# Bias tables prepared a stage earlier, closing products as transpositions, and centring moved to GpSimd in a vision tower

### What is the reference?

```python
def _layernorm(x, axis=-1, eps=1e-05):
    m = jnp.mean(x, axis=axis, keepdims=True)
    v = jnp.var(x, axis=axis, keepdims=True)
    return (x - m) / jnp.sqrt(v + eps)

# involution: 9 taps per position, computed from the input
wdyn = jnp.einsum('ok,bkhw->bohw', conv2_w, y) + conv2_b[None, :, None, None]
out = jnp.einsum('bckhw,bkhw->bchw', patches, wdyn)

# first attention: softmax(QK/sqrt(d) + bias) V, the bias a function of the distance alone
for n, T in enumerate(NUM_SCALES):          # (24.0, 720.0)
    bias = bias + beta[n] * jnp.cos(two_pi * absdiff / T)

h = _L0_tok_ref(x, ...)                                   # involution
h = h + _L0_attn_ref(_layernorm(h, axis=-1), ...)
h = h + _L0_ffn_ref(_layernorm(h, axis=-1), ...)          # shared and routed experts
h = h + _L1_attn_ref(_layernorm(h, axis=-1), ...)         # linear attention
h = h + _L1_ffn_ref(_layernorm(h, axis=-1), ...)          # attention and experts
```

### What was edited?

Three things change. The loads of the tables and GpSimd's preparation move into the involution stage, the loads ahead of those of the shifts and rows, the preparation ahead of GpSimd's products; the spreading product and its copy come one per group of the normalisation, after the group's turns and its copy. In the three normalisations with a mean, GpSimd makes the centred rows. The closing products of the experts are `transpose` calls in place of products with the identity.

```diff
-def involution_stage(nc, t, H):
+def involution_stage(nc, t, H, following):
...
+                following.load_tables(sp)
                 sp.dma_start(taps[S:S + 1, :, :], t["conv2_b"]).then_inc(shifts_in, 16)
                 sp.dma_start(tap_shifts[:, :, :], t["tap_shifts"]).then_inc(shifts_in, 16)
                 sp.dma_start(shifts[:, :, :], t["shifts"]).then_inc(shifts_in, 16)
                 for q in range(CH):
                     sp.dma_start(x[:, q, :, :], t["x_rows"][:, q, :, :]).then_inc(rows_in[q], 16)
+                following.load_rest(sp)
...
             @block.gpsimd
             def _(pool):
+                following.prepare(pool)
                 pool.wait_ge(mid_ready, 1)
...
-            if setup is not None:
-                block.gpsimd(setup.prepare)
+
+            if centred:
+                @block.gpsimd
+                def _(pool):
+                    for g in range(NG):
+                        pool.wait_ge(mean_ready, g + 1)
+                        pool.tensor_tensor(xc[:, g, :, :, :], rows(H, g), wide(0, g % 2), ALU.add).then_inc(xc_ready, 1)
...
                         if centred:
+                            if g >= 2:
+                                dve.wait_ge(xc_ready, g - 1)
                             dve.tensor_reduce(stat(0, k), rows(H, g), AX.X, ALU.add).then_inc(v_step, 1)
                             dve.wait_ge(v_step, n + 1)
                             dve.tensor_scalar(st[:, 0, k, :], st[:, 0, k, :], -1.0 / C, None,
-                                              ALU.mult).then_inc(v_step, 1)
-                            dve.wait_ge(v_step, n + 2)
-                            n += 2
-                            dve.tensor_tensor(xc[:, g, :, :, :], rows(H, g), wide(0, k), ALU.add).then_inc(xc_ready, 1)
+                                              ALU.mult).then_inc(mean_ready, 1)
+                            n += 1
...
-                    if g == 2 and setup is not None:
-                        setup.keep(act)
+                    if 0 < g <= NG and setup is not None:
+                        setup.keep(act, g - 1)
...
-                    if g == 1 and setup is not None:
-                        setup.spread_out(pe)
+                    if setup is not None:
+                        setup.spread_out(pe, g)
...
-    def spread_out(self, pe):
-
-        pe.wait_ge(self.spread_step, 1)
-        for i, bank in enumerate(self.spread_banks):
-            pe.matmul(bank[:, 0:self.QUARTER], self.spread_p[:, :], self.spread_k[:, i * self.QUARTER:(i + 1) * self.QUARTER],
-                      start=True, stop=True).then_inc(self.spread_mm, 1)
+    def spread_out(self, pe, i):
+
+        pe.matmul(self.spread_banks[i][:, 0:self.QUARTER], self.spread_p[:, :],
+                  self.spread_k[:, i * self.QUARTER:(i + 1) * self.QUARTER], start=True, stop=True).then_inc(self.spread_mm, 1)
...
                         for s in range(SUB):
-                            mm = pe.matmul(fin_ps[:, s * P:(s + 1) * P], o_sb[:, s * P:(s + 1) * P], ident[:, :],
-                                           start=True, stop=True)
+                            mm = pe.transpose(fin_ps[:, s * P:(s + 1) * P], o_sb[:, s * P:(s + 1) * P], ident[:, :])
...
-        involution_stage(nc, t, H)
         with ExitStack() as c2:
+            given = Attention0Setup(nc, c2, t)
+            involution_stage(nc, t, H, given)
             XT = c2.enter_context(nc.sbuf_tensor("XT", [B * C, N], F32))
-            given = Attention0Setup(nc, c2, t)
-            norm_stage(nc, "ln1_", H, XT, ident, True, 1e-5, paired=True, load=given.load, setup=given)
+            norm_stage(nc, "ln1_", H, XT, ident, True, 1e-5, paired=True, setup=given)
```

More of the change, by code:

```diff
@@ L268, in norm_stage @@
         xn_ready, transposed, xt_ready = sem("xn_ready"), sem("transposed"), sem("xt_ready")
-        var_ready, xc_ready = sem("var_ready"), sem("xc_ready")
+        var_ready, xc_ready, mean_ready = sem("var_ready"), sem("xc_ready"), sem("mean_ready")
         def rows(x, g):
@@ L429, in banks, with load_tables @@
         self.spread_banks = [ctx.enter_context(nc.psum_tensor(f"at0_spread_ps{i}", [P, QB], F32)) for i in range(4)]
-    def load(self, sp):
-        t, half = self.t, lambda a: slice(a * C, (a + 1) * C)
+    def load_tables(self, sp):
+        t = self.t
         sp.dma_start(self.beta4[:, :], t["at0_beta4"]).then_inc(self.spread_in, 16)
@@ L438, in load, with load_rest @@
         sp.dma_start(self.table[:, :], t["at0_table"]).then_inc(self.table_in, 16)
+    def load_rest(self, sp):
+        t, half = self.t, lambda a: slice(a * C, (a + 1) * C)
         for a in range(2):
@@ L472, in prepare, with keep @@
         pool.memset(self.QB_rows[:, :], 0.0).then_inc(self.rows_zero, 1)
-    def spread_out(self, pe):
-        pe.wait_ge(self.spread_step, 1)
-        for i, bank in enumerate(self.spread_banks):
-            pe.matmul(bank[:, 0:self.QUARTER], self.spread_p[:, :], self.spread_k[:, i * self.QUARTER:(i + 1) * self.QUARTER],
-                      start=True, stop=True).then_inc(self.spread_mm, 1)
[L481 to L487, removed]
+    def spread_out(self, pe, i):
+        pe.matmul(self.spread_banks[i][:, 0:self.QUARTER], self.spread_p[:, :],
+                  self.spread_k[:, i * self.QUARTER:(i + 1) * self.QUARTER], start=True, stop=True).then_inc(self.spread_mm, 1)
+    def keep(self, act, i):
+        act.wait_ge(self.spread_mm, i + 1)
+        act.activation(self.spread[:, i * self.QUARTER:(i + 1) * self.QUARTER], self.spread_banks[i][:, 0:self.QUARTER],
+                       ACT.Copy).then_inc(self.spread_ready, 1)
 def attention0_stage(nc, H, XT, identb, given):
```

### Where does the old version spend its time?

The page is one execution under the profiler, slowest core; times in us unless marked ns, Lnnn a source line. Parts: engine busy times, 40 slices in busy tenths (PEclk is TensorE's granted clock), DMA queues, the critical chain, the costliest instruction groups (busy, mean ns, idle before and its releaser), DMA issues. The chain is left out here.

```text
span 2707.7 us, 36084 instructions
## 1 busy us (share of the span) xinstructions
PE 2463.1 (91%) x13916; PEld 966.1 (36%) x13916; DVE 1709.6 (63%) x2871; ACT 1286.9 (48%) x1505; POOL 908.5 (34%) x752
## 2 busy tenths in 40 slices
PE   7589999999999689997868899999999998769998
PEld 3233333333333243332655433333333332243232
DVE  6655454544545346556665689998888883048887
ACT  1323333333333355554334676666666666643332
POOL 5347777777778500000348820000000000100000
PEclk9689999999999789999877999999999999969999
DMA  2000000000000113332000000000000000035554
GB/s 70 18 1 1 1 1 1 1 1 1 1 1 1 27 64 125 126 116 83 9 3 2 1 2 1 1 1 1 1 1 1 1 2 1 1 90 173 170 171 143
DMA packets 34858, 95.65 MB, mean 35 GB/s; under 512 B 8736, under 2 KB 12773, under 8 KB 34381
## 3 DMA queue, kind: packets, MB, share of 16 engines
q1 hardware_dynamic: 34688, 93.36, 10.7%
HBM read 90.42 MB, written 2.72 MB: 34 GB/s over the span
## 5 line engine op out<-in xcount | busy, mean ns | idle before, releaser
L1247 DVE TENSOR_REDUCE at_mx<-at_max_ps 128x1 f32<-128x512 f32 (+3 forms) x1152 | 669.7, 639 | 143.9 <-PE at_max_ps L1101 89.2
L1178 ACT ACTIVATE at_probs<-at_exp_ps 128x1024 f32<-128x1024 f32 (+3 forms) x576 | 523.9, 951 | 263.7 <-PE at_exp_ps L1123 203.5
L705 POOL TENSOR_TENSOR at_total<-at_total,at_probs 128x1024 f32<-128x1024 f32 x224 | 527.8, 2356 | 124.5 <-ACT at_probs L659 107.6
L741 DVE CUSTOM_DVE_ANT_0 at_with_bias<-at_max_ps,at_spread 128x1024 bf16<-128x1024 f32 x256 | 313.2, 1223 | 332.8 <-PE at_max_ps L582 332.8
L659 ACT ACTIVATE at_probs<-at_exp_ps 128x1024 f32<-128x1024 f32 x256 | 262.5, 1025 | 395.7 <-PE at_exp_ps L609 386.7
L1101 PE MATMUL at_max_ps<-at_KT,at_QT 96*128 96x512 bf16 (+3 forms) x1152 | 370.4, 371 | 5.9 <-DVE at_mx L1247 5.2
L1123 PE MATMUL at_exp_ps<-at_QT,at_KT 99*128 99x512 bf16 (+3 forms) x1152 | 331.2, 365 | 6.8 <-ACT at_probs L1178 5.0
L1542 PE MATMUL moe_up<-XT,moe_w 64*128 64x512 f32 x1280 | 333.8, 636 | 1.2 <-DVE moe_hidden L1666 0.8
L1484 DVE TENSOR_TENSOR moe_hidden<-moe_hidden,moe_gate_wide 128x1024 f32<-128x1024 f32 (+1 forms) x152 | 253.0, 1669 | 84.6 <-DMA moe_gate_wide<-moe_gates_scratch 83.2
L1138 PE MATMUL at_o_ps<-at_probs,at_V 128*32 128x512 f32 (+3 forms) x2304 | 288.2, 572 | 12.2 <-ACT at_probs L1178 12.0
L1220 POOL TENSOR_TENSOR at_heads<-at_heads,at_rec 128x1024 f32<-128x1024 f32 x16 | 30.4, 1901 | 742.0 <-DVE at_rec L1265 741.8
(11 more groups left out here) (274 smaller groups left out, 2623.6 us busy)
## 6 DMA issues: line engine op xcount, KB each, us to landing
moe_gate_wide<-moe_gates_scratch SPq DMA_DIRECT2D x128, 512.0 KB, 3.9
moe_gate_wide<-moe_gates_scratch SPq DMA_DIRECT2D x48, 192.0 KB, 3.3
inv_rows<-x_rows_dram SPq DMA_DIRECT2D x8, 264.0 KB, 7.5
inv_chan<-x_chan_dram SPq DMA_DIRECT2D x4, 512.0 KB, 6.4
moe_gate_wide<-moe_gates_scratch SPq DMA_DIRECT2D x16, 128.0 KB, 2.5
out_dram<-U SPq DMA_DIRECT2D x16, 128.0 KB, 3.0
moe_w<-moe_w_dram SPq DMA_DIRECT2D x3, 576.0 KB
moe_w<-moe_w_dram SPq DMA_DIRECT2D x2, 704.0 KB
```

The lines of the kernel that those rows point to most:

```text
L705: pool.tensor_tensor(block_sum, block_sum, probs[:, n % PROBS, :, :], ALU.add).then_inc(total_step, 1)
L741: dve.tensor_tensor_reduce(with_bias[:, :], max_ps[:, :, :].rearrange("p a q -> p (a q)"), spread[:, start:start + 1024], 1.0, LOWEST, ALU ...
L1178: act.activation(probs[:, units % PROBS, :, c0:QB], exp_ps[slot % 2][:, :, c0:QB], ACT.Exp, scale=HD ** -0.5).then_inc(slot_done, 1)
L1247: dve.tensor_reduce(mx[:, n % 2, h * SUB + s, c:c + 1], max_ps[maxes % MAX_BUFS][:, 0:keys], AX.X, ALU.max).then_inc(max_read, 1)
```

### What were the times without the change?

| | |
|---|---|
| time, median of 3 runs | 2714.42 us (2710.76 to 2721.64) |
| profiled execution | time 2709.54 us, span 2707.7 us |
| busy: PE, DVE, ACT, POOL | 91%, 63%, 48%, 34% |
| involution | to about 65 us; PE busy 42.45 of the 46 us from 20 to 66, granted clock 1.00 |
| first normalisation | first sum starts at 65.63, last copy of XT ends at 99.02; granted clock 0.50 |
| second normalisation | last copy of XT ends at 955.44 |
| first experts, 956 to 1280 us | PE busy 310.6 of 324 us, granted clock 0.96 |
| second experts, 2420 to 2708 us | PE busy 271.1 of 288 us, granted clock 0.99 |

### What did the forecast say?

Each stage was taken as bounded by an engine of its own, TensorE in both expert stages. The terms -7 - 6 - 0.6 + 3.5 = -10 gave 2704 us, range 2696 to 2714.

### Did it help?

Change in run time: -0.61%.

The kernel with the change took 2696.3 us (median of 8 runs, 2693.9 to 2700.0) beside 2709.0 us for the kernel before, run in the same sessions. The ratio is 0.9939, with a 95% interval of 0.9926 to 0.9951: 0.6% faster. The profiled execution has a span of 2692.1 us, 15.6 less than that of before.

The account below looks back on a forecast made before the run.

Parts of the forecast that it names:

- centring on GpSimd: All three normalisations: GpSimd takes some 2.4 us per group, VectorE waits about as long as it saves; minus 0.3 in two.
- the moved preparation in the first normalisation: First normalisation: the held scaling of 2.28 us and ScalarE's wait behind four table copies both go; minus 6 us.
- the involution: Involution stage: preparation ends near 24, GpSimd's first product starts later than 20.41, TensorE waits for its third; plus 3.5 us.
- the closing products: Both expert stages, TensorE setting the pace: 1.16 us becomes 0.66 in 16 blocks, a few waiting for a transfer; minus 7.
- the account of the wait: Normalisations: while GpSimd centres, VectorE's small scaling is held up, about as long as the 1.2 us pass it loses per group.
- the second experts' share: Second experts: their part of the 7 us taken off for 16 blocks of both expert stages at 0.5 us each.
- The late start of GpSimd's products: Involution: tables queue behind 2 MB of loads, land near 14, preparation ends near 24, ahead of products that started at 20.41.

### Why was the prediction wrong?

The prediction took 10 us off 2714.4, called a change within 0.5% the likeliest (0.68), and gave 2704 us, 2696 to 2714. The kernel became 0.6% faster, 2696.3 beside 2709.0 us. By the two profiles the sum was 15.5 us and not 10. Nearly every mechanism was named, but two gains were too small or missing: centring on GpSimd gave 5.4 us where 0.6 was put down, and an earlier rise of TensorE's clock gave 2.8 where nothing was. Three other terms were too favourable: the moved preparation in the first normalisation by 0.8 us, the involution by 1.0, the closing products by 1 to 2. These errors partly hid the first two, so the 10 us were nearer to the measured time than the terms deserved.

**The main cause.** Two things make the kernel faster. The closing products as transpositions took 4.0 us off the first experts, eight blocks at 0.5, and under 1 us off the second; with them alone the kernel ran at 0.9974 of before (0.9959 to 0.9989). Centring on GpSimd took 1.8 us off each of the three normalisations, 5.4 in all. In each of the four kernels that had it, with all of VectorE's sums in SBUF, the first experts also came 2.8 to 2.9 us sooner to the point where TensorE first turns the gates; with centring alone the granted clock up to there was 0.69 instead of 0.59. By the times that kernel, which centred so in two of the three normalisations, ran at 0.9986 of before (0.9971 to 1.0002), so the gain of centring is read from the traces, which repeat it to 0.1 us. The moved preparation took 5.2 us off the first normalisation and gave 4.5 back in the involution; the kernel with it alone ran at 0.9992 (0.9980 to 1.0005). By the two profiles: +4.5 - 7.0 (first normalisation) - 3.6 (the other two) - 4.0 - 2.8 (first experts) - 1.9 (second experts) - 0.7 (all else) = -15.5, of the 15.6 by which the span fell. The last two terms, 2.6 us, are within what differs between kernels that are equal there, and the first is that of one execution: the four kernels with this preparation came 4.5 to 7.1 us late.

**Centring: the step that failed.** The prediction gave GpSimd 2.4 us for a group, from twice a row of 512 elements at 1.18, and concluded that VectorE would wait about as long as it saved, 0.3 us for a whole normalisation. That it would be held up was right; the size was not. GpSimd's pass took 1.90 us. Half of it is hidden under VectorE's sum of the squares, and VectorE lost 0.68 us per held scaling (0.85 instead of 0.17) against the 1.22 us pass that it no longer makes; a middle group takes it 5.14 us instead of 5.72. Had the pass lasted 2.36, the 0.46 more would have left 0.1 us per group of that gain. That is an estimate of 0.3 to 0.5 us for a normalisation, where the prediction had 0.3. So the price of the pass is what failed, and not the account of the wait. The page before had two rows of GpSimd over 1,024 elements:

```profile
L705 POOL TENSOR_TENSOR at_total<-at_total,at_probs 128x1024 f32<-128x1024 f32 x224 | 527.8, 2356 | 124.5 <-ACT at_probs L659 107.6
...
L1220 POOL TENSOR_TENSOR at_heads<-at_heads,at_rec 128x1024 f32<-128x1024 f32 x16 | 30.4, 1901 | 742.0 <-DVE at_rec L1265 741.8
```

The first adds two full tensors and takes 2,356 ns. The second multiplies by one number for each 64 elements, which is how the mean enters in centring, and takes 1,901. The prediction doubled a row with half the count, whose second input is repeated in another pattern, in place of taking the row of the same form. The Trainium skill (GPSIMD Engine Reference, 4.1 Engine selection) puts GpSimd at about half VectorE's speed for operations with two inputs; here it was 1.90 to 1.22 us, a factor of 1.6.

**What holds VectorE up.** The prediction took a scaling of 2.28 us beside GpSimd's multiplication as its evidence, and that reading stands. Replacing the scaling by a sum of two tensors in SBUF left it at 0.85 us; letting it read PSUM brought it to 0.17 us in the midst of GpSimd's pass, and the normalisation from 25.5 to 24.1 us. VectorE's sums over 1,024 elements ran at their usual 1.21 us beside GpSimd's pass. The timeline of the kernel before has one case more. Its GpSimd wrote a memset from 74.97 to 78.48, which reads nothing; VectorE's product of two tensors beside it took its usual 1.22 us, and the scaling lasted until 78.52:

```profile
75.28 1.22 DVE L317 TENSOR_TENSOR ln_centred<-ln_centred,ln_stats 128x1024 f32<-128x1024 f32 x1
...
77.67 0.85 DVE L297 TENSOR_SCALAR ln_stats<-ln_stats 128x16 f32<-128x16 f32 x1
```

The Trainium skill (SBUF — State Buffer, the section on its two separate sides) says that VectorE and GpSimd lock one pair of ports for a whole instruction, where VectorE's operation runs in a two-port mode, or has two inputs in SBUF and GpSimd's reads SBUF too. By that rule both forms of the scaling wait, and the one from PSUM doesn't; the runs agree on these three, on the scaling and the product beside the memset, and on the sums if they are taken as operations with one port.

**The closing products.** The prediction took off 7 us for 16 blocks at 0.5 us, less a few that wait for a transfer. The price per block was right to the hundredth, 1.16 to 0.66 us. Mis-sized is the second experts' share: 3 us were left for it, and from their second turn of the gates to the end four of the five kernels with transpositions were 0.7 to 1.0 us shorter; the fifth, with sums in PSUM, was 0.5 longer. What TensorE waits for there is no transfer. Before each of these turns it waited 1.0 us for VectorE, which prepares the gates among two passes of 1.22 us for each hidden block, and the turns came every 35.5 us with the product and every 35.5 to 35.8 with the transposition. A shorter product only brings TensorE sooner to its waits: over the whole program, the idle time ahead of the first product of a hidden block rose from 1.2 to 2.9 us.

**The preparation.** For the first normalisation 6 us were taken off without any gain from centring; it was 5.2 without it and 7.0 with. For the involution 3.5 us were added, and it was 4.5 in the profile of the changed kernel. The late start of GpSimd's products was foreseen well: the preparation was to end near 24, and the first product started at 23.49. Missed was what the wait does to TensorE: 3.04 us without work, and the three products behind it took 1.43, 2.07 and 1.53 us; from the start of the first of them to that of the fourth 4.46 us passed instead of 3.05, at a granted clock of 0.63. That is the other 1.4 us, beside 3.1 for GpSimd's late start. With the memset put ahead of the wait for the tables, the wait was 0.73 us, no product was slowed, the first normalisation started at 66.1 instead of 70.1 us, and the kernel ran at 0.9919 of before (0.9895 to 0.9943). So it was the length of GpSimd's chain, not the loads, and the return of the clock was part of the price.

**The clock at the start of the first experts.** The prediction has no such term. From its first product to the first turn of the gates this stage took 22.0 to 22.2 us in the three traces where VectorE centres in the normalisation ahead, and 19.2 to 19.3 in four of the five where GpSimd does. The clock stood at 1.2 GHz for the first 14 to 15 us of the stage in the former and for 5.0 to 5.3 in the latter. The fifth, whose sums of squares go to PSUM and whose normalisation is the shortest of all, has 13.9 and 21.8 us. So a shorter normalisation is not enough. What fixes the moment at which the clock rises is left open; that 2.8 us of the measured gain hang on it is shown.

### What carries over to other kernels?

Price a moved operation by a row with the same engine, the same count and the same form (1,901 and 2,356 ns stood for one count on one page), and ask how much of the engine it leaves is then held up: here a scaling of 0.17 us became 0.85, and reading its operand from PSUM took that back. A gain in the faster of two nearly balanced engines is swallowed by the slower; look at the idle time ahead of its operations before multiplying by the number of blocks. Work that is put ahead of a critical chain should be split into what needs its inputs and what doesn't: the memset of 3.5 us had 14 us of idle time in front of it.

### What did the runs show of the hardware?

A wait of 0.7 us in the midst of TensorE's products left the next ones at 1.12 us. Waits of 3.0 to 4.4 us, in four kernels, were followed by three to four products at up to 2.08 us, and the granted clock of that stretch was 0.63 in the one with 3.0. A float32 product of 128 columns is issued in two pieces and its transposition in one: four of them took 1.16 and 0.66 us. VectorE's 128x16 operation on SBUF lasted until the end of GpSimd's pass, whether it took a number or a second tensor, and 0.17 us with its input in PSUM. Beside a memset of GpSimd the one with a number was held too, and a product of two tensors was not.
